# Another written order of tiles and first loads in a four-layer graph kernel

**Profiler page.** How to read it: one execution, slowest core, us unless ns; L and a number is a source line. 1 busy time by engine, 2 the same in 40 slices (tenths; PEclk the granted TensorE clock), 3 DMA queues, 4 the chain that set the end, 5 groups by cost and what they waited for, 6 DMA issues and landing times.

```text
span 887.2 us, 10887 instructions
## 1 busy us (share of the span) xinstructions
PE 815.2 (92%) x3596; PEld 648.5 (73%) x3596; DVE 759.5 (86%) x1330; ACT 651.0 (73%) x1057; POOL 175.7 (20%) x176
## 2 busy tenths in 40 slices
PE   0279999999898999999999999989999999999998
PEld 0168778778676877677668878768778888888887
DVE  5588999988979997688787788789899998999996
ACT  3578865767898957778777677767677687786773
POOL 2123214230331210202321010432423200000000
PEclk9999999999999999999999999999999999999999
DMA  8999999978566766799787779669769979999991
GB/s 350 421 420 420 393 394 365 349 300 327 190 245 243 277 255 255 277 373 362 266 338 267 286 291 366 238 258 360 282 257 377 353 309 362 356 382 372 388 351 48
DMA packets 40664, 282.18 MB, mean 318 GB/s; under 512 B 4512, under 2 KB 4640, under 8 KB 6816
## 3 DMA queue, kind: packets, MB, share of 16 engines
q1 hardware_dynamic: 39456, 279.40, 81.8%
q10 hardware_dynamic: 1152, 2.10, 0.6%
HBM read 279.38 MB, written 2.10 MB: 317 GB/s over the span
## 4 chain that ended last, share of the span: by engine, by line
PE 49%; DVE 20%; DMA 13%; ACT 8%; POOL 5%; issue 4%; SPq 1%; ACTq 0%; DVEq 0%; POOLq 0%
PE acc L1127 15%; PE acc L1130 15%; PE acc L1129 15%; DVE lo L783 10%; DMA raw<-adj_tiles 7%; DMA raw<-adj_rows 6%; ACT hi L633 3%; ACT h L656 2%; PE acc L1121 2%; DVE stats L802 2%; POOL raw L1243 1%; POOL rstd L1218 1%; DVE relu_o L822 1%; ACT s_hi L645 1%; POOL ln_bias L1224 1%
## 5 line engine op out<-in xcount | busy, mean ns | idle before, releaser
L783 DVE TENSOR_TENSOR lo<-raw,hi 128x1024 fp32r<-128x1024 f32 x446 | 534.6, 1229 | 62.4 <-ACT hi L633 49.6
L633 ACT CAST hi<-raw 128x1024 fp32r<-128x1024 f32 x446 | 459.6, 1050 | 155.6 <-PE acc L1130 133.4
L1127 PE MATMUL acc<-hi,s_hi 128*128 128x512 f32 x972 | 389.1, 400 | 32.2 <-DVE s_lo L1042 16.8
L1130 PE MATMUL acc<-hi,s_lo 128*128 128x512 f32 x972 | 380.6, 392 | 0.0
L1129 PE MATMUL acc<-lo,s_hi 128*128 128x512 f32 x972 | 380.4, 391 | 0.0
L1127 PEld LDWEIGHTS acc<-hi,s_hi 128*128 128x128 f32 x972 | 183.8, 189 | 82.5 <-DVE lo L783 20.1
L1130 PEld LDWEIGHTS acc<-hi,s_lo 128*128 128x128 f32 x972 | 183.3, 189 | 39.1
L1129 PEld LDWEIGHTS acc<-lo,s_hi 128*128 128x128 f32 x972 | 183.7, 189 | 37.9 <-issue 1.7
L1222 POOL TENSOR_TENSOR ln_scale<-var_eps,minus_half 128x4 f32<-128x4 f32 x24 | 40.4, 1685 | 232.9 <-DVE minus_mean L812 232.9
L1243 POOL TENSOR_TENSOR raw<-raw,ident 128x128 f32<-128x128 f32 x64 | 56.0, 906 | 125.2 <-DMA raw<-adj_tiles 59.6
L656 ACT ACTIVATE h<-x,ln_bias,ln_scale 128x128 f32<-128x128 f32 x128 | 52.8, 483 | 36.1 <-POOL ln_bias L1224 36.0
(11 more groups left out here) (138 smaller groups left out, 553.9 us busy)
## 6 DMA issues: line engine op xcount, KB each, us to landing
raw<-adj_tiles SPq DMA_DIRECT2D x236, 1024.0 KB, 6.1
raw<-adj_rows SPq DMA_DIRECT2D x28, 1024.0 KB, 11.1
x<-x_rows SPq DMA_DIRECT2D x8, 256.0 KB, 9.3
out_rows<-x ACTq DMA_DIRECT2D x8, 256.0 KB, 4.6
w<-weights SPq DMA_DIRECT2D x1, 256.0 KB, 3.2
bias<-biases SPq DMA_DIRECT2D x1, 192.0 KB, 3.4
```

The source lines that it names most:

```text
L633: nc.scalar.copy(hi[:, NO[u] % SPLIT, :], raw[:, SLOT[n], hh * UNIT:(hh + 1) * UNIT]).then_inc(hi_ready, 1)
L783: nc.vector.tensor_tensor(lo[:, NO[u] % SPLIT, :], src, hi[:, NO[u] % SPLIT, :].bitcast(FP32), ALU.subtract).then_inc(lo_ready, 1)
L1127: nc.tensor.matmul(acc[bank][:], s_hi[layer % 2][:, j, :], a, start=run not in started, stop=False)
L1130: last = nc.tensor.matmul(acc[bank][:], s_lo[layer % 2][:, j, :], a, start=False, stop=ends)
```

**Old kernel.**

| | before |
|---|---|
| median of 3 runs | 896.69 us (894.6 to 899.7) |
| the profiled execution | 888.96 us, span 887.2 us |
| TensorE (PE) busy | 815.2 us, 92% of the span |
| VectorE (DVE) busy | 759.5 us, 86% |
| ScalarE (ACT) busy | 651.0 us, 73% |
| GpSimd (POOL) busy | 175.7 us, 20% |
| loads of tiles, of pieces, 1 MB each | 236, 28 |
| moved by DMA | 282.18 MB, mean 318 GB/s |
| chain of waits, share of the span | PE 49%, DVE 20%, DMA 13%, ACT 8%, POOL 5%, issue 4%, SPq 1% |

**Computes.**

```python
def _L0_gnn_ref(input, adj, W, b):
    A = adj + jnp.eye(adj.shape[0], dtype=adj.dtype)
    D = 1.0 / jnp.sqrt(jnp.sum(A, axis=1))
    A = A * D[:, None] * D[None, :]
    return jax.nn.relu(A @ (input @ W) + b)

def _L1_gnn_ref(x, adj, weight, bias):
    h = proj(mobius_matvec(weight, x, C_IN), C_IN)
    h = proj(mobius_add(h, proj(expmap0(bias[None, :], C_IN), C_IN), C_IN), C_IN)
    h = proj(expmap0(adj @ logmap0(h, C_IN), C_IN), C_IN)
    return proj(expmap0(jax.nn.relu(logmap0(h, C_IN)), C_OUT), C_OUT)

# _L2_gnn_ref: as layer 0, with the weight behind the product and no relu
# _L3_gnn_ref: relu(adj @ (X @ weights))
h = jnp.maximum(_layernorm(x, axis=-1), 0.0)
x = x + _L0_gnn_ref(h, adj, L0_gnn_W, L0_gnn_b)
h = jnp.maximum(_layernorm(x, axis=-1), 0.0)
x = x + _L1_gnn_ref(h, adj, L1_gnn_weight, L1_gnn_bias)
h = jnp.maximum(_layernorm(x, axis=-1), 0.0)
x = x + _L2_gnn_ref(h, adj, L2_gnn_W, L2_gnn_b)
h = jnp.maximum(_layernorm(x, axis=-1), 0.0)
x = x + _L3_gnn_ref(h, adj, L3_gnn_weights)
```

**Modification.** The order of the tiles and the order of the first loads are written anew. Counted from the lists: the tiles that serve two layers in one visit go from 20 to 17 (for layers 1 and 2 from 10 to 6, for layers 2 and 3 from 5 to 6), so that 239 tiles are loaded instead of 236; the unsplit tiles go from 13 to 11; the pieces that VectorE sums go from 11 to 10. One of the four tiles in `BY_ADDING` is another. The sum of the upper pieces is written to `deg1` and completed there, instead of passing through `above_sum`. The copy into the staging buffer waits, beside what it waited for, until the unsplit tiles of the slab that it replaces have been used.

```diff
--- before.py
+++ after.py
@@ -40,32 +40,32 @@
 SUM_BANKS = 3
 
 
-BY_ADDING = {(4, 2), (5, 1), (7, 1), (7, 4)}
+BY_ADDING = {(4, 2), (5, 1), (7, 1), (7, 6)}
 
 
 
 
 SPLIT_ORDER = """
-    10:0p 30:0p 00:0p 20:0p 21:0p 11:0p 31:0p 40:0p 41:0p 50:0p 51:0p 22:0p 32:0p 42:0p 52:0p 60:0e 33:0p 61:0e 62:0e 43:0p
-    63:0e 71:0e 70:0e 53:0p 72:0e 73:0e 54:0p 44:0p 64:0e 74:0e 55:0p 65:0e 34:0e 75:0e 76:0e 45:0e 46:0e 35:0e 77:0e 66:0e
-    57:0e 67:0e 56:0e 47:0e 36:0e 12:0e 13:0e 37:0e 27:0e 24:0e 26:0e 23:0e 25:0e 15:0e 16:0e 17:0e 14:0e 07:0e1p 17:1p
-    02:0e 04:0e1p 06:0e1p 05:0e1p 14:1p 15:1p 03:0e1p 24:1p 16:1p 27:1p 01:0e 13:1p 25:1p 02:1p 12:1p 23:1p 36:1p 35:1p
-    34:1p 67:1p 37:1p 26:1p 01:1e 47:1p 46:1p 11:1e 00:1e 10:1e 21:1e 32:1e 57:1p 45:1p 22:1e 33:1e 56:1p 20:1e 40:1e2p
-    31:1e 42:1e 30:1e 41:1e 41:2p 44:1e 70:1e 43:1e 42:2p 51:2p 43:2p 50:1e2p 52:1e2p 71:1e 53:1e2p 55:1e 70:2p 54:1e2p
-    51:1e 71:2p 62:1e2p 61:1e2p 73:1e 63:2p 73:2p 60:1e 65:1e 63:1e 77:1e 64:1e 64:2p 66:1e 60:2p 74:1e 75:1e2p 72:1e2p
-    21:2p 65:2p 76:1e2p 32:2p 20:2p 30:2p 74:2p 31:2p 10:2p 77:2e 55:2e 47:2e 67:2e 66:2e 45:2e 46:2e 35:2e 57:2e 56:2e
-    34:2e 37:2e3p 44:2e 27:2e3p 36:2e3p 26:2e 35:3p 33:2e 23:2e 22:2e 34:3p 15:2e 14:2e 25:2e 24:2e 13:2e 11:2e 24:3p 12:2e
-    26:3p 15:3p 17:2e 05:2e 23:3p 16:2e3p 25:3p 04:2e 04:3p 07:3p 00:2e 01:2e 03:2e 05:3p 07:2e 03:3p 12:3p 17:3p 02:2e3p
-    01:3p 21:3e 06:2e 13:3p 56:3p 06:3p 45:3p 57:3p 14:3p 67:3p 76:3e 73:3e 46:3p 22:3e 20:3e 47:3p 00:3e 42:3e 11:3e 10:3e
-    70:3e 43:3e 72:3e 40:3e 62:3e 55:3e 50:3e 66:3e 74:3e 52:3e 54:3e 53:3e 77:3e 51:3e 61:3e 44:3e 63:3e 75:3e 30:3e 71:3e
-    41:3e 33:3e 64:3e 65:3e 32:3e 60:3e 31:3e
+    10:0p 00:0p 30:0p 20:0p 31:0p 11:0p 21:0p 41:0p 50:0p 22:0p 51:0p 52:0p 32:0p 40:0p 42:0p 60:0e 63:0e 33:0p 61:0e 43:0p
+    62:0e 71:0e 70:0e 53:0p 72:0e 54:0p 44:0p 73:0e 74:0e 64:0e 75:0e 65:0e 55:0p 34:0e 35:0e 56:0e 67:0e 57:0e 77:0e 66:0e
+    46:0e 45:0e 76:0e 47:0e 25:0e 36:0e 37:0e 24:0e 12:0e 27:0e 23:0e 14:0e 26:0e 13:0e 16:0e 15:0e 17:0e 07:0e1p 14:1p
+    17:1p 25:1p 04:0e1p 15:1p 02:0e 05:0e1p 06:0e1p 03:0e1p 01:0e 02:1p 13:1p 35:1p 34:1p 36:1p 24:1p 16:1p 23:1p 26:1p
+    27:1p 37:1p 12:1p 67:1p 00:1e 33:1e 20:1e 45:1p 46:1p 30:1e 01:1e 32:1e 47:1p 11:1e 10:1e 56:1p 21:1e 40:1e 22:1e 57:1p
+    40:2p 71:1e 31:1e 42:1e 55:1e 43:1e 41:1e 41:2p 44:1e 70:1e 50:1e 50:2p 42:2p 43:2p 53:1e2p 52:1e 51:1e2p 71:2p 54:1e
+    73:1e 73:2p 64:1e 62:1e 65:1e 60:1e 54:2p 52:2p 61:1e2p 60:2p 66:1e 63:1e2p 62:2p 75:1e2p 76:1e 74:1e2p 77:1e 72:1e
+    65:2p 30:2p 21:2p 76:2p 20:2p 72:2p 70:2p 31:2p 64:2p 32:2p 34:2e 56:2e 47:2e 57:2e 77:2e 46:2e 66:2e 67:2e 33:2e 10:2p
+    25:2e 55:2e 44:2e 35:2e 45:2e 23:2e 27:2e3p 37:2e3p 36:2e3p 22:2e 26:2e 26:3p 15:2e 24:2e 35:3p 14:2e 16:2e3p 24:3p
+    13:2e3p 11:2e 14:3p 34:3p 12:2e 17:2e 17:3p 67:3p 25:3p 03:2e 15:3p 02:3p 04:2e3p 23:3p 05:2e 01:2e 02:2e 03:3p 06:2e
+    05:3p 51:3e 00:2e 07:2e 07:3p 57:3p 12:3p 74:3e 06:3p 56:3p 71:3e 72:3e 01:3p 77:3e 75:3e 21:3e 50:3e 10:3e 22:3e 20:3e
+    11:3e 55:3e 46:3p 65:3e 45:3p 47:3p 63:3e 44:3e 43:3e 41:3e 40:3e 76:3e 42:3e 64:3e 30:3e 73:3e 33:3e 53:3e 61:3e 70:3e
+    60:3e 52:3e 32:3e 54:3e 00:3e 66:3e 62:3e 31:3e
 """
 
 
 
 FIRST_ORDER = """
-    0.0 0.1 0.2 00 0.3 10 0.4 0.5 0.6 1.0 1.1 1.2 1.3 21 1.4 30 11 1.5 2.0 20 2.1 31 2.2 2.3 22 40 2.4 41 3.0 50 51 33 32
-    3.1 42 3.2 3.3 52 60 61 44 4.0 70 62 4.1 43 63 71 4.2 53 5.0 55 65 72 54 73 5.1 66 74 64 6.0 77 76 75
+    00 30 0.0 0.1 0.2 0.3 11 0.4 0.5 0.6 10 1.0 1.1 1.2 1.3 1.4 1.5 20 2.0 31 2.1 21 2.2 2.3 22 41 2.4 50 32 52 51 3.0 3.1
+    33 42 40 3.2 3.3 60 63 43 61 4.0 62 4.1 4.2 71 44 70 5.0 53 54 72 55 5.1 66 64 65 73 74 76 6.0 75 77
 """
 
 
@@ -103,7 +103,7 @@
 ADDING = {g for tiles in ADDED for g in tiles}
 
 
-WHOLE_AT = {(1, 1), (1, 2), (1, 4), (1, 5), (2, 0), (2, 2), (2, 3), (2, 4), (3, 4), (4, 1), (4, 2), (4, 4), (7, 0)}
+WHOLE_AT = {(1, 2), (1, 4), (1, 5), (2, 2), (2, 3), (2, 4), (3, 4), (4, 0), (4, 4), (7, 0), (7, 1)}
 WHOLE = {g for g, (i, c, jobs, _) in enumerate(TILE_ORDER) if [layer for layer, _ in jobs] == [1] and (i, c) in WHOLE_AT}
 HALVES = [u for u in range(UNITS) if u // 2 not in WHOLE]
 NO = {u: n for n, u in enumerate(HALVES)}
@@ -126,7 +126,7 @@
 
 
 PIECES = [piece_segments(i) for i in range(SLABS)]
-BY_VECTOR = {(0, 1), (0, 2), (0, 3), (0, 5), (0, 6), (1, 2), (1, 4), (2, 1), (3, 1), (4, 0), (4, 2)}
+BY_VECTOR = {(0, 0), (0, 2), (0, 4), (0, 6), (1, 1), (1, 3), (2, 1), (2, 4), (4, 0), (4, 1)}
 
 
 def load_order():
@@ -189,6 +189,11 @@
 def uses(layer, c):
 
     return 2 * max(g for g, t in enumerate(TILE_ORDER) if t[1] == c and layer in [j for j, _ in t[2]]) + 2
+
+
+def whole_uses(c):
+
+    return max([2 * g + 2 for g in WHOLE if TILE_ORDER[g][1] == c], default=0)
 
 
 
@@ -323,7 +328,8 @@
                 step("PE", ("turn_h", 0, i), ("h", 0, i), *([("hT", *before_n)] if n else [("deg1", LAST)]))
                 step("ACT", ("hT", 0, i), ("turn_h", 0, i), *([("times_w", *before_n)] if n else []))
                 step("PE", ("times_w", 0, i), ("hT", 0, i), *([("dot", *before_n)] if n else [("row_sum", LAST)]))
-                step("ACT", ("m", 0, i), ("times_w", 0, i), *([("s_lo", 1, FINISH[0][n - STAGED])] if n >= STAGED else []))
+                step("ACT", ("m", 0, i), ("times_w", 0, i), *([("s_lo", 1, FINISH[0][n - STAGED])] if n >= STAGED else []),
+                     *([("unit", whole_uses(FINISH[0][n - STAGED]) - 1)] if n >= STAGED and whole_uses(FINISH[0][n - STAGED]) else []))
                 step("DVE", ("dot", 0, i), ("m", 0, i))
             else:
                 step("ACT", ("s_hi", layer + 1, i), ("h", layer, i), ("unit", uses(layer - 1, i) - 1))
@@ -473,7 +479,6 @@
         scaled = relu_o[0]
         row_part = [hT, *o_sb]
         above = sb("above", [P, SLABS, TILES, SEGMENTS])
-        above_sum = sb("above_sum", [P, TILES])
         ident = sb("ident", [P, P])
         ones = sb("ones", [P, P])
         mean_r = sb("mean_r", [P, P], FP32R)
@@ -720,6 +725,8 @@
                     act.wait_ge(m_ready, n + 1)
                     if n >= STAGED:
                         act.wait_ge(s_lo_ready, s_count(1, FINISH[0][n - STAGED]))
+                        if whole_uses(FINISH[0][n - STAGED]):
+                            act.wait_ge(unit_used, whole_uses(FINISH[0][n - STAGED]))
                     src = m_ps[:, :, 0:2 * (F + 1)].rearrange("p b (t f) -> p b t f", f=F + 1)[:, :, :, 0:F]
                     nc.scalar.copy(stage(i).rearrange("p (b t) f -> p b t f", b=2), src).then_inc(m_copied, 1)
                     act.wait_ge(m_copied, n + 1)
@@ -1023,13 +1030,13 @@
                         dve.wait_ge(pieces_act, pieces_done("ACT", i))
                         if pieces_done("DVE", i):
                             dve.wait_ge(pieces_dve, pieces_done("DVE", i))
-                        nc.vector.tensor_reduce(above_sum[:], above[:, i, :, :], mybir.AxisListType.X, ALU.add).then_inc(above_summed, 1)
+                        nc.vector.tensor_reduce(deg1[:, i, :], above[:, i, :, :], mybir.AxisListType.X, ALU.add).then_inc(above_summed, 1)
                 if name == "deg1":
                     i = which[0]
                     dve.wait_ge(deg_ready, i + 1)
                     if i < LAST:
                         dve.wait_ge(above_summed, i + 1)
-                        nc.vector.scalar_tensor_tensor(deg1[:, i, :], deg_ps[:, 0:TILES], 1.0, above_sum[:], ALU.add,
+                        nc.vector.scalar_tensor_tensor(deg1[:, i, :], deg_ps[:, 0:TILES], 1.0, deg1[:, i, :], ALU.add,
                                                        ALU.add).then_inc(deg1_ready, 1)
                     else:
                         nc.vector.tensor_scalar(deg1[:, i, :], deg_ps[:, 0:TILES], 1.0, None, ALU.add).then_inc(deg1_ready, 1)
```

**Forecast.** TensorE was taken to bound the kernel nearly everywhere behind the opening, loads in the opening. Less TensorE work (-1.8 us) and an allowance for its gaps (-2 us) gave about 893 us, 8 times in 10 between 882 and 905.

**Outcome.** Faster: a run takes 1.1% less time than it did.

| | before | after |
|---|---|---|
| median | 895.64 us (894.25 to 899.7, 4 runs) | 885.42 us (884.72 to 886.36, 4 runs) |
| ratio of the times | | 0.9889, 95% interval 0.9857 to 0.9921 |
| the profiled execution | 888.96 us, span 887.2 us | 884.72 us, span 883.0 us |
| TensorE busy | 815.2 us | 811.4 us |
| VectorE busy | 759.5 us | 768.5 us |

The kernel became 1.1% faster, about 10 us. The profiled execution of the kernel before is shorter than its other runs, so the two spans show only 4.2 us of that.

A forecast was written before the change was run, and what follows sets the result against it.

The forecast's parts named there:

- The new order and TensorE's gaps: TensorE's gaps, such as 4.9 us between 220 and 260 us: rows don't decide; 2 us of gain allowed.
- Two unsplit tiles turned into split ones: TensorE's matmuls for two tiles: 6.9 us unsplit, 5.1 us split, so 1.8 us less work.
- The ten more units (half tiles) on VectorE and ScalarE: Mostly where tiles no longer serve layers 1 and 2 together: 12.3 us and 10.5 us more work, expected off the path.
- The way to 905 us: Ten extra units fall where VectorE bounds, as at 220 to 260 us; most of 12.3 us shows; slower: chance 0.25.
- The later row sums of slab 0: Opening: they wait for ten loads instead of nine, 2.5 us more; slab 1's, 17 instead of 18, give about that back.
- The added wait: Staging-buffer copy: should cost nothing, since the unsplit tile it waits for stands ahead of slab 0's last ones.

The follow-up runs named there:

- all lists old: The code after with every list as before, only the in-place sum changed, against the kernel before; also the second profile of the old order: 894.51 us, ratio 0.9994.

**Why the prediction was right in its direction and too small.**

The forecast was 893 us, 0.4% below 896.7 us, with a range of 882 to 905 us; 885.42 us was measured, 1.1% below the kernel before. **The main cause is the opening: between 100 and 200 us tile loads come late less often, and TensorE stands less (about 5.4 us). The rest comes from the middle, where layer 1 ends and layer 2 begins: TensorE has a little less work there and stands a little less (about 4.1 us).** With the opening's lists alone renewed (the first 81 tiles, the first loads, and who sums which pieces), the kernel took 889.29 us in place of 895.6 us (ratio 0.994, interval 0.9922 to 0.9959); with the middle's alone (the tiles up to the last part, and which of them stay unsplit), 891.52 us (0.9954, 0.9935 to 0.9973); with the last part's alone, 894.54 us, not different from none (0.9947 to 1.0012). That the direction came out right is in part luck: of the 3.8 us forecast, 2 us were an allowance for something that the prediction's rows, by its own words, don't decide, and it gave a faster kernel a chance of 0.43.

- **The new order and TensorE's gaps: 2 us were allowed, and this term was sized far too small.** The prediction looked at TensorE's gap between 220 and 260 us, which stayed (4.9 us idle before, 5.9 us after). The one that closed lies between 100 and 200 us. There TensorE was busy for 95.0 us with 423 matmuls in the profile before and for 99.6 us with 450 after; a second profile of the old order had 92.0 us and 400. With all lists old ScalarE waited 13.5 us for tiles to land in this stretch, and 7.8 us with the new opening (16.2 us in the profile before, 10.0 us in that after); the last of the first loads landed at 186.0 us with all lists old and at 178.8 us with the opening new. With the old first loads under the new order of tiles the last landed at 205.6 us, TensorE stood 15.6 us in this stretch, and the kernel took 914.96 us. The rows of before already held this gap: 38.2 us busy of 40 between 100 and 140 us and 37.7 us between 140 and 180 us, with the DMA share at 0.99 and 0.91.
- **A busy share alone made that gap look small.** In this stretch TensorE's busy time rose by 4.8% (99.6 / 95.0), but its matmuls by 6.4% (450 / 423) and its weight loads' time by 6.9% (81.2 / 76.0). The Trainium skill says in Perfetto Trace Analysis, section Identifying the Most-Contended Engine, that the busy share of matmuls is a poor measure of the room left, since they are pipelined, and that the busy time of weight loads is a better one; these rows agree.
- **Two unsplit tiles turned into split ones: the term was 1.8 us less work for TensorE, and a pair of traces agrees; but the set of unsplit tiles is tied to the order.** With the middle's lists alone renewed, and with them the set, TensorE was busy in the middle for 197.2 us in place of 199.4 us, and idle for 6.3 us in place of 7.7 us. With the old 13 unsplit tiles put back into the whole new order the kernel took 893.92 us in place of 885.42 us, and TensorE was idle for 10.4 us of the middle in place of 3.6 us. These 8.5 us are twice what the new middle gives, so they are the price of a set that does not fit its order, and not the worth of two unsplit tiles. What the prediction left out is that an unsplit tile on TensorE holds up the split units behind it: in the middle ScalarE waited 42.1 us for TensorE in place of 28.0 us, and TensorE then waited 7.2 us for VectorE's remainders in place of 1.8 us. The wait of ScalarE alone does not cost this: in the kernel before it was 42.0 us too, with 4.4 us of TensorE for remainders and a middle of 206.9 us in place of 213.0 us. The run exchanged four tiles for two others, so how much is the number and how much the place of them stays open. That the backlog makes the later wait is read from the traces; no run took it away by itself.
- **The ten more units (half tiles) on VectorE and ScalarE were expected to stay off the path, and did.** They come from three more tiles loaded and two more split, and cost 13.2 us and 10.2 us of busy time. With the middle's lists alone renewed there are twelve more; VectorE was busy for 13.6 us more in the middle, and the kernel was 4.1 us faster. The way to 905 us, with most of the 12.3 us showing, did not happen.
- **The later row sums of slab 0: right in size, and won back.** They were to come 2.5 us later, for one load more ahead of them, and slab 1's were to give that back; the tenth load landed at 32.6 us after the change where the ninth had landed at 30.0 us, and the first matmul of a tile began at 45.7 us instead of 41.5 us. By the 16th tile the kernel after was 1.5 us later than the old order in its second profile (112.4 and 110.9 us); between the 16th and the 35th tile it then won 10.7 us (80.6 and 91.3 us; 85.5 us in the first profile).
- **The added wait: nothing, as expected.** The copy into the staging buffer that waits for an unsplit tile began 41 us after TensorE was done with that tile (356.4 and 315.2 us). The new code with all lists old took 894.51 us, ratio 0.9994 (0.9972 to 1.0016); that covers the degrees added in place, but not the wait, which is not built with the old lists.

The kernel before varies more than the kernel after (889.7 to 901.5 us over its 44 runs beside the experiments, 884.7 to 886.4 us over four runs after). In the profiles of old openings the stretch from tile 16 to 35 took 85.5, 91.3, 88.3 and 90.4 us, in those of the new one 79.9, 80.6 and 80.6 us, so part of the variation lies there. Which of two things makes the opening faster, the order of the tiles or that of the first loads, can't be divided, since the old first loads don't fit the new order of tiles.

**What to carry to other kernels.**

Where a stream of loads feeds several engines through a few slots, look for stretches in which TensorE is at 95% while the queue is at its limit or just under it, and count matmuls there, not busy time. Here the order of the work, the order of its loads and the choice of unsplit tiles are one design: the old first loads in the new order cost 29.5 us, the old unsplit set 8.5 us. Work that spares two engines by occupying a third for longer is not to be costed by that engine's time alone; look at what stands behind it in the buffers.

**What the runs showed of the hardware.**

A short wait of TensorE can come with a second cost. With all lists old, 175 to 185 us (the columns are those of the busy times by stretch, the granted clock third from the end):

```profile
170.00:175.00 5.00, 4.81 (x21) 3.58 (x20) 4.90 (x6) 2.51 (x3) 4.31 (x4) 1.00 0.99 364
175.00:180.00 5.00, 3.23 (x9) 2.50 (x10) 5.00 (x7) 3.94 (x10) 0.00 (x0) 0.73 0.69 252
180.00:185.00 5.00, 5.00 (x26) 4.27 (x25) 3.95 (x7) 2.29 (x3) 1.64 (x2) 0.93 0.93 387
```

TensorE had waited 2.0 us until 176.8 us; at 177.3 us the granted clock fell to half for 3.4 us, from 2.4 to 1.2 GHz, which takes up to 1.7 us more (an estimate: half of the 3.4 us). The Trainium skill names these two levels in TensorE: Matmul & The Clock Gate, section What's actually happening. The mean granted clock was 0.994 in this run, 0.998 after the change and 0.981 with the old first loads under the new order of tiles. Between 100 and 200 us it was 0.98 in three of the four profiles with the old opening and 1.00 in the three with the whole new one. Over all runs it was 0.991 on average for the kernel before (27 runs) and 0.995 with the opening's lists alone renewed (7 runs). Of some 890 us that difference is about 4 us at most (an estimate): a part of what the new opening gives may be clock rather than waiting, and the runs do not divide the two.
